# Hybrid two-layer network on one core: the placing of batch 2 ahead of batch 3's normalising, ranks and exponential of batch 0 ahead of the last output product, and projections without the wait for GpSimd's clearings

## The diff under test

place(2) goes ahead of scaled(3) in VectorE's program of the stages 5 and 7. In the causal attention TensorE and VectorE wait for the clearings (c_setup) behind the projections of queries and keys, not ahead of them. At its end TensorE takes ranks(0) ahead of logits(2) and of the last output product, ScalarE takes weight(0), the exponential of batch 0's gap, ahead of high_rows(1) and of the last reciprocal, and the last attention product moves from GpSimd to VectorE, behind place(0); route(1) goes between that product and the last residual.

```diff
--- before.py
+++ after.py
@@ -1018,8 +1018,8 @@
             q, sw = layers.index(p), p in swiglu
             constants, scaled, route, place, table = moe_front_dve(dve, own, p)
             if p in early:
+                place(2)
                 scaled(3)
-                place(2)
                 route(3)
                 place(3)
             else:
@@ -1819,7 +1819,6 @@
         def causal_pe(pe, p):
             start(pe, p, by_chunk=True)
             norm_pe(pe, norm_of[p][0], x, p)
-            pe.wait_ge(c_setup, 2)
             pe.wait_ge(xn_ready, NB * xns[p][0] + NB)
 
             def bank_of(k):
@@ -1909,6 +1908,7 @@
             for i in range(NG):
                 project(i)
             pe.wait_ge(c_parts_done, NG)
+            pe.wait_ge(c_setup, 2)
             for s in range(FIRST_UNIT, LAST_UNIT + 1):
                 if 0 <= s < CU:
                     scores(s, 0)
@@ -1942,9 +1942,9 @@
                 logits(0)
                 variance(2)
                 logits(1)
+                ranks(0)
                 logits(2)
                 project_out(NB - 1)
-                ranks(0)
                 ranks(1)
                 ranks(2)
             else:
@@ -2007,9 +2007,9 @@
                 roots(1)
                 roots(2)
                 high_rows(0)
+                weight(0)
                 high_rows(1)
                 reciprocal(NB - 1)
-                weight(0)
                 high_rows(2)
                 weight(1)
                 weight(2)
@@ -2050,7 +2050,8 @@
             if 7 in early:
                 pool.wait_ge(c_pv_done, CU)
                 moe_pool_consts(pool, own, 7)
-            attended(NB - 1)
+            if 7 not in early:
+                attended(NB - 1)
             if 7 in early:
                 moe_scatter(pool, 7, range(EARLY))
 
@@ -2061,7 +2062,6 @@
             for c in range(NB):
                 dve.wait_ge(rstd_ready, NB * singles + c + 1)
                 nc.vector.tensor_tensor(xn[:, c, :], P[:, c, :], rstd[:, c, :], ALU.mult).then_inc(xn_ready, 1)
-            dve.wait_ge(c_setup, 2)
 
             def maxima(m, j):
                 G, t = max_tile(m)
@@ -2094,6 +2094,11 @@
                                       P[:, JOB_BANKS[k % 3], :].rearrange("p (t h n) -> p t h n", t=T, h=H1))\
                   .then_inc(c_job_read, 1)
 
+            def attended(b):
+                dve.wait_ge(c_rec_done, b + 1)
+                dve.wait_ge(c_num_read, 64 * GROUPS * (b + 1))
+                nc.vector.tensor_tensor(c_attn, c_num[:, b % 2, :], c_den[:, b % 2, :], ALU.mult).then_inc(c_attn_done, 1)
+
             def residual(b):
                 k = job_index("out", b)
                 dve.wait_ge(c_job_ready, k + 1)
@@ -2102,6 +2107,7 @@
 
             for i in range(NG):
                 parts(i)
+            dve.wait_ge(c_setup, 2)
             for s in range(FIRST_UNIT, LAST_UNIT + 1):
                 if v_unit(s) is not None:
                     take_values(v_unit(s))
@@ -2124,8 +2130,9 @@
                 route(0)
                 scaled(2)
                 place(0)
+                attended(NB - 1)
+                route(1)
                 residual(NB - 1)
-                route(1)
                 place(1)
                 route(2)
             else:
```

## The computation

```python
def _layernorm(x, axis=-1, eps=1e-05):
    m = jnp.mean(x, axis=axis, keepdims=True)
    v = jnp.var(x, axis=axis, keepdims=True)
    return (x - m) / jnp.sqrt(v + eps)
...
    def _L1_attn_b_ref(x, Wq, Wk, Wv, Wo, bo):
...
        Q = to_heads(x @ Wq)
        K = to_heads(x @ Wk)
        V = to_heads(x @ Wv)
        scale = 1.0 / jnp.sqrt(jnp.asarray(HD, x.dtype))
        scores = jnp.einsum('bhqd,bhkd->bhqk', Q, K) * scale
        causal_mask = jnp.triu(jnp.ones((s, s), dtype=bool), k=1)
        scores = jnp.where(causal_mask, jnp.asarray(-1000000.0, scores.dtype), scores)
        weights = jax.nn.softmax(scores, axis=-1)
        attn = jnp.einsum('bhqk,bhkd->bhqd', weights, V)
        attn = attn.reshape(b, s, D_OUT)
        return attn @ Wo + bo

    def _L1_ffn_ref(x, gate_w, gate_b, w1, b1, w2, b2):
...
        gate = jax.nn.softmax(xf @ gate_w + gate_b)
        topv, topi = jax.lax.top_k(gate, K)
        topv = topv / topv.sum(-1, keepdims=True)
        combine = (jax.nn.one_hot(topi, gate.shape[-1], dtype=xf.dtype) * topv[..., None]).sum(1)

        def body(acc, p):
            w1e, b1e, w2e, b2e, ce = p
            h = jax.nn.relu(xf @ w1e + b1e)
            y = h @ w2e + b2e
            return (acc + y * ce[:, None], None)
...
    x = x + _L1_attn_a_ref(_layernorm(x, axis=-1), L1_attn_a_Wq, L1_attn_a_bq, L1_attn_a_Wk, L1_attn_a_bk, L1_attn_a_Wv, L1_attn_a_bv, L1_attn_a_phase_bias)
    x = x + _L1_ffn_ref(_layernorm(x, axis=-1), L1_ffn_gate_w, L1_ffn_gate_b, L1_ffn_w1, L1_ffn_b1, L1_ffn_w2, L1_ffn_b2)
    x = x + _L1_attn_b_ref(_layernorm(x, axis=-1), L1_attn_b_Wq, L1_attn_b_Wk, L1_attn_b_Wv, L1_attn_b_Wo, L1_attn_b_bo)
    x = x + _L1_ffn_ref(_layernorm(x, axis=-1), L1_ffn_gate_w, L1_ffn_gate_b, L1_ffn_w1, L1_ffn_b1, L1_ffn_w2, L1_ffn_b2)
```

## Baseline

| | before |
|---|---|
| median of 3 runs | 1637.27 us (1632.58 to 1638.55) |
| profiled execution, its own time | 1638.49 us |
| its span | 1636.7 us |
| busy: PE, DVE, ACT, POOL | 1266.0, 978.3, 892.5, 828.6 us |
| chain that ended last: PE, DVE, POOL, issue | 60%, 15%, 8%, 7% |
| scatters, L1102 POOL, 128 of them | mean 985 ns, and 0.30 us between two |
| granted TensorE clock, 1245 to 1253 us | 1.00 |
| 1253 to 1261 us (no matmul) | 0.78 |
| 1261 to 1276 us, 1276 to 1291 us (projections) | 0.89, 1.00 |
| 1475 to 1490 us, 1490 to 1505 us, 1505 to 1520 us | 0.64, 0.50, 0.50 |
| stage 7: denominators landed, reciprocal, GpSimd's product | 1478.83, to 1480.1, 1480.21 to 1481.5 us |
| stage 7: last output product, PE; residual, DVE | 1481.62 to 1483.67; 1485.94 us |
| stage 7: routing of batch 1, of batch 2; placing's last step of batch 3 | 1486.60, 1492.74; 1511.06 us |

### Profiler output for the unedited kernel

One profiled execution on the slowest core, in us unless ns is written; L12 is line 12 of the kernel. 1 busy time (PEld: TensorE's weight loads), 2 busy tenths in 40 slices (PEclk: granted clock), 3 DMA queues, 4 the chain that ended last, 5 costly groups with the idle time before them and its releaser, 6 DMA issues.

```text
span 1636.7 us, 26072 instructions
## 1 busy us (share of the span) xinstructions
PE 1266.0 (77%) x8496; PEld 653.7 (40%) x8496; DVE 978.3 (60%) x1936; ACT 892.5 (55%) x1622; POOL 828.6 (51%) x731
## 2 busy tenths in 40 slices
PE   4666634977999999999870996782996888883596
PEld 1222223863223223232240884341883333331485
DVE  4999883755654655546253676544552777755353
ACT  7877542545665665656450554631772466661483
POOL 1888544641765765657516561034683033335484
PEclk8899966989999999999885997895998899995799
DMA  9999603239999000000021222001222012211223
GB/s 265 157 108 152 2 31 114 76 94 196 71 195 53 1 1 0 1 1 1 1 108 54 75 62 62 0 20 38 78 64 60 13 40 54 57 44 38 66 81 101
DMA packets 240612, 107.82 MB, mean 66 GB/s; under 512 B 108642, under 2 KB 232162, under 8 KB 239460
## 3 DMA queue, kind: packets, MB, share of 16 engines
q1 hardware_dynamic: 230500, 85.55, 35.4%
q0 software_dynamic: 9984, 20.60, 3.7%
HBM read 35.79 MB, written 68.21 MB: 64 GB/s over the span
## 4 chain that ended last, share of the span: by engine, by line
PE 60%; DVE 15%; POOL 8%; issue 7%; ACT 4%; DMA 3%; SPq 1%; DVEq 0%; POOLq 0%; ACTq 0%
PE P L480 13%; PE P L1319 8%; POOL s_slots L1102 5%; PE P L1303 5%; DVE WK L416 4%; DVE WK L2071 3%; PE P L910 3%; PE P L1278 3%; PE P L931 2%; PE P L1896 2%; PE P L909 2%; PE P L1334 2%; PE P L911 2%; PE P L1327 2%; PE P L1841 2%
## 5 line engine op out<-in xcount | busy, mean ns | idle before, releaser
L1117 POOL DMA_INDIRECT s_outs<-WK x184 | 220.3, 1197 | 143.7 <-ACT WK L1001 105.0
L1455 POOL TENSOR_TENSOR WK<-WK 128x1024 f32<-128x1024 f32 x96 | 226.4, 2358 | 58.1 <-ACT WK L1404 57.6
L1495 DVE TENSOR_REDUCE y<-P 128x2 f16<-128x1024 f32 x128 | 157.6, 1231 | 150.7 <-PE P L1278 150.7
L1102 POOL DMA_INDIRECT s_slots<-WK x128 | 126.1, 985 | 132.4 <-DVE WK L792 96.1
L480 PE MATMUL P<-WK,w_hl 128*128 128x256 f16 (+1 forms) x1380 | 174.1, 280 | 3.9 <-issue 1.3
L1404 ACT ACTIVATE WK<-P 128x512 f32<-128x512 f32 x256 | 138.9, 595 | 50.5 <-PE P L1306 50.5
L365 POOL TENSOR_TENSOR WK<-WK 128x512 f32<-128x512 f32 x64 | 129.4, 2023 | 57.4 <-ACT WK L349 41.3
L480 PEld LDWEIGHTS P<-WK,w_hl 128*128 (+1 forms) x1380 | 133.4, 105 | 30.5 <-issue 13.2
L1319 PE MATMUL P<-WK 128*64 128x512 f32 x512 | 138.1, 618 | 0.2 <-ACT WK L1404 0.2
L909 PE MATMUL P<-w_hl,WK 128*128 (+1 forms) x644 | 123.8, 221 | 10.0 <-DVE WK L1066 9.9
L2071 DVE CUSTOM_DVE_ANT_0 WK<-P,WK 128x128 bf16<-128x128 f32 (+3 forms) x256 | 110.6, 487 | 28.0 <-PE P L1858 27.9
(11 more groups left out here) (268 smaller groups left out, 2674.5 us busy)
## 6 DMA issues: line engine op xcount, KB each, us to landing
s_slots<-blank SPq DMA_DIRECT2D x4, 10270.0 KB, 73.9
WK<-s_slots SPq DMA_DIRECT2D x92, 130.0 KB
WK<-s_outs SPq DMA_DIRECT2D x32, 256.0 KB, 4.8
c_bounce<-raw SPq DMA_DIRECT2D x16, 256.0 KB, 2.0
s_outs<-WK POOLq DMA_INDIRECT x184
s_slots<-WK POOLq DMA_INDIRECT x128, 2.3
raw<-in_f_up SPq DMA_DIRECT2D x1, 2048.0 KB, 7.7
raw<-in_f_down SPq DMA_DIRECT2D x1, 2048.0 KB, 11.9
```

Source lines behind the costliest of these rows:

```text
L1102: nc.gpsimd.indirect_dma_start(s_slots[q], bass.IndirectOffsetOnAxis(ap=s_pos[:, t, i:i + 1], axis=0), rows_u[:, t, i, :], None).then_inc( ...
L1117: nc.gpsimd.indirect_dma_start(s_outs, bass.IndirectOffsetOnAxis(ap=blk_u[:, slot, t, TOK_SLOT:TOK_SLOT + 1], axis=0), s_o[:, ring, t, :], ...
L1455: nc.gpsimd.tensor_tensor(a_sum[:, g % 2, :, :], first, a_pt[:, m % PBUF, :, :], ALU.add)\
L1495: nc.vector.tensor_reduce(out=a_nm[:, g % 2, t, 0:65:64], in_=P[:, 0:2, :], op=ALU.max, axis=AX.X, negate=True).then_inc(a_max_done, 1)
```

## A guess before measuring

In three places the wait that ends last bounds the kernel and is shortened: 4.5 + 5.6 + 1.5 (TensorE's clock) + 8 = 19.6 us, giving 1618 us, range 1611 to 1626.

## Measured

Run time went down by 1.0%.

| | before | after |
|---|---|---|
| median | 1637.54 us (5 runs, 1632.58 to 1641.68) | 1619.98 us (5 runs, 1616.61 to 1625.48) |
| ratio | | 0.9899, 95% interval 0.9867 to 0.9931 |
| span of the profiled execution | 1636.7 us | 1618.2 us |
| busy: PE, DVE, ACT, POOL | 1266.0, 978.3, 892.5, 828.6 us | 1267.1, 977.4, 892.0, 822.9 us |

The kernel became 1.0% faster. The engines did the same work; most of POOL's 5.7 us less lie in the scatters of results (L1117: 220.3 to 216.4 us) and in the attention product (1.26 us) that left it.

The account below looks back on a forecast made before the run.

Parts of the forecast that it names:

- three local gains: Stage-5 front 4.5 us, causal attention's projections 5.6 us plus 1.5 us for the clock, stage 7's scatters 8 us.
- Batch 2's placing ahead of batch 3's normalising: Stage-5 front: batch 2 scatters from about 1112.9, batch 3 becomes the limit and starts near 1125.3, not 1129.8; gain 4.5 us.
- Projections ahead of the clearings' end: Causal attention: projections could start at 1255.7, when the last normalised batch is written, instead of 1261.35; gain 5.6 us.
- TensorE's clock there: Projections: idle falls from 8.7 to about 3 us, so the clock probably stays at 2.4 GHz; 1.5 us more.
- Ranks, exponential and product at the attention's end: Into stage 7: placing starts near 1474.4, scattering near 1477.4, 8.8 us earlier; gain 8 us after deductions.
- batches 1 and 3 coming late: Stage 7: batch 1 arrives 0.5 us late, batch 3, due at 1507.8, should just be in time; gain 8 us.
- The way to the other side: VectorE's wait for the last denominators delays batches 1 and 3, projections' lead lost; 1633 us, within 0.5%: 0.06.

## Afterwards

### Why the prediction was right

The forecast was 1618 us by three local gains that add up to 19.6 us; the kernel took 1619.98 us where it had taken 1637.54, and, measured again beside another set of runs, 1621.29 where it had taken 1639.15. The main cause is that three waits were shortened, each the last to end at its place: 4.6 us in stage 5's front, 5.6 us ahead of the causal attention's projections, and 8.9 us between the attention's last values and the first scatter of stage 7. With one part changed at a time the kernel took 1634.06, 1632.03 and 1632.63 us beside 1637.07. In the traces the stretches with changed instructions or a changed clock gained 19.1 us together, and the others lost 0.6 us. The forecast number is close partly by luck, since two misses partly offset each other: from the first projection to the last copy of values 0.4 us were gained, where 1.5 us were forecast for the clock, and the end of the attention with its scatters gained 8.5 us, where 8 were forecast.

- **Batch 2's placing ahead of batch 3's normalising: 4.5 us forecast, 4.6 us in the trace.** The forecast took the earlier start of batch 2's scatters (7 us) and then asked what would wait next: batch 3, whose placing only moves by 0.7 us. The trace has just that, 2.85 us of idle GpSimd ahead of batch 3. With this order alone the ratio was 0.9984 (0.9974 to 0.9994), 1.0 to 4.3 us; that the timed value is below the local one isn't explained.

- **Projections ahead of the clearings' end: 5.6 us forecast, 5.6 us measured.** From the stage's first matmul to the first projection it took 15.74 us and takes 10.12. With this alone the ratio was 0.9966 (0.9952 to 0.9979).

- **TensorE's clock there: 1.5 us forecast; 1.4 us gained in the projections (29.18 to 27.74 us), 1.6 us lost in the attention's last group of values.** Another 0.6 us were gained in the units between, from a cause that isn't traced. TensorE idled 8.7 us before the first projection and now idles 3.1 us. Window of the kernel before over the first 3.65 us of projections, and of the kernel after over its first 3.96 us (PE, PEld, DVE, ACT, POOL busy, granted clock, DMA share, GB/s):

```profile
1261.35:1265.00 3.65, 3.65 (x5) 1.67 (x6) 0.00 (x0) 0.19 (x1) 0.00 (x0) 0.60 0.00 0
```

```profile
1251.04:1255.00 3.96, 3.96 (x9) 1.82 (x10) 0.88 (x1) 1.24 (x2) 3.96 (x4) 1.00 0.00 0
```

  A granted clock of 0.60 is mostly 1.2 GHz, 1.00 is 2.4 GHz: five matmul records in 3.65 us against nine in 3.96. The Trainium skill, page TensorE: Matmul & The Clock Gate, section "Part 1: The HAM clock gate", has it that the slower state is the default and that activity releases it; by that rule a shorter idle time keeps the projections fast, and the trace agrees (0.60 behind 8.7 us of idle time, 1.00 behind 3.1 us). The step that missed is that the forecast looked at this one stretch alone. Windows over the same 39 matmul records of the last group of values, before and after:

```profile
1458.80:1463.88 5.08, 3.63 (x39) 1.21 (x40) 0.00 (x0) 2.72 (x6) 1.99 (x5) 1.00 0.16 55
```

```profile
1446.48:1453.14 6.66, 5.14 (x39) 1.39 (x40) 0.00 (x0) 2.72 (x6) 1.98 (x5) 0.74 0.17 50
```

  The second of these windows in three pieces:

```profile
1446.48:1447.60 1.12, 0.00 (x0) 0.01 (x1) 0.00 (x0) 1.12 (x3) 0.41 (x1) 1.00 0.05 8
1447.60:1451.40 3.80, 3.78 (x20) 0.81 (x20) 0.00 (x0) 1.22 (x3) 1.09 (x3) 0.55 0.21 73
1451.40:1453.14 1.74, 1.36 (x23) 0.56 (x20) 0.00 (x0) 0.38 (x1) 0.49 (x2) 1.00 0.17 28
```

  The work is the same, the clock is 0.74 and was 1.00, and the group takes 1.6 us more. TensorE had idled 1.12 us just before the fall to the lower level; the kernel before has the same 1.12 us of idle time there and keeps 1.00. The fall shows in all four profiled kernels that hold all three parts, two of them with a small part put back (6.61 to 6.66 us), and in none of the three that hold one part alone (5.08 us), one execution each. What brings it about isn't settled: the changed code of the attention's end acts only behind it, and with the projections alone moved the group kept its 5.08 us.

- **Ranks, exponential and product at the attention's end: 8.8 us forecast for the first scatter, 8.9 us measured.** The forecast took off 0.8 us again for batches 1 and 3 coming late. Batch 1's scatters follow batch 0's with the usual 0.30 us between them, and batch 3's placing is done 4 us ahead of its turn (1493 us against 1497.0): this step took off too much. The reciprocal of the last denominators ends 0.3 us behind the first scatter (1466.92 against 1466.59 us), not 2.7 us as the forecast's figures have it (1480.1 against 1477.4). The slower last values (1.6 us) hold back the first batches but not the DMAs that the denominators pass through, and these were 0.9 us shorter (19.1 us from the last but one copy out of PSUM to the reciprocal, before 20.0; 18.7 to 19.1 us in the four kernels with all three parts, 19.8 to 20.3 us in the others). Of the 8.9 us the product's place on VectorE gives about 1.4: with the product back on GpSimd the first scatter came 1.4 us later, at 1624.78 us in all, and a larger share isn't excluded by that timing.

- **What no term stood for: the placing order in stage 7.** Alone it is worth nothing there, since the scatters ran without a gap before. Once batch 0 scatters early it is worth something: with the attention's end changed alone, and so the old order, GpSimd idled 3.06 us ahead of batch 2, and with the whole change but the old order in stage 7 1.30 us, where 0.30 us is usual. So 1.0 us of the whole gain is this pair's; it is seen in the trace alone, and the time, 1620.35 us against 1621.29 us, can't show it. The three parts timed alone give 12.8 us together, the whole 16.2 to 16.5 us. The intervals are too wide to say that this difference is real.

The way to the other side, scatters that end as before, a projections' lead lost to waiting for the clearings, and only 4.5 us left, didn't come. VectorE waited just 0.59 us for the reciprocal ahead of the last product. The clearings ended at 1256.6 us, 22 us ahead of the last projection's end. With the attention's end alone VectorE waited 2.79 us there, and 2.8 of the 8.9 us were lost through the old placing order; with the change the scatters of stage 7 lost 0.4 us, by a single long one of 1.64 us.

### What to carry to other kernels

A move in an in-order queue is priced in two steps: how much earlier the held work can start, by the wait before it, and then which batch or engine waits last, which caps the gain (7 us of earlier start gave 4.6 here). An order that is worth nothing by itself, because a back-to-back chain hides it, can be worth something once another edit starts that chain earlier (here 1.0 us, in the traces alone); price edits on the timeline that the others leave behind. Where a wait covers several consumers, as one for all clearings did, put it in front of the first instruction that reads or writes what was cleared. A clock that is forecast for one stretch has to be looked up in the later ones too: 1.4 us gained in the projections stood against 1.6 us lost some 190 us behind them.

### What the runs showed of the hardware that was not expected

The same 39 matmul records of the last group of values took 5.08 us before and in the three kernels with one part alone, and 6.61 to 6.66 us in the four with all three parts, with a granted clock of 1.00 and of 0.74 and the same 1.12 us of idle time ahead of them. So the same instructions with the same idle time can get either level of the clock; that the earlier start of the work causes it isn't shown. VectorE's copy of a 128x128 mask took 3.62 us beside a clearing of 3.51 us on GpSimd, where an operation of that shape took 0.23 us elsewhere, and its 128x1024 parts that read SBUF and PSUM took 1.28 us with and without a clearing beside them.
